# Layer 1 fed by DMA transposes of the scratch rows, with its column sums taken inside block 0

**Profile.** One profiled execution on the slowest core, in us unless ns is written; L12 is line 12 of the kernel. 1 busy time (PEld: TensorE's weight loads), 2 busy tenths in 40 slices (PEclk: granted clock), 3 DMA queues, 4 the chain that ended last, 5 costly groups with the idle time before them and its releaser, 6 DMA issues.

```text
span 2598.0 us, 54987 instructions
## 1 busy us (share of the span) xinstructions
PE 2474.8 (95%) x20063; PEld 1538.0 (59%) x20190; DVE 2344.6 (90%) x4181; ACT 1442.8 (56%) x1953; POOL 156.7 (6%) x69
## 2 busy tenths in 40 slices
PE   6799899999999999988999999999999999999998
PEld 6555454545454545545666666666666666666665
DVE  6989798888888888877999999999999999999998
ACT  2777676767676767754444444444444444444444
POOL 1000000000000000000000000000000000000000
PEclk9999999999999999999999999999999999999999
DMA  7588787878787887844000000000000000000000
GB/s 243 189 271 290 252 286 255 287 259 289 260 285 264 281 279 270 287 134 129 1 8 8 4 4 8 8 4 4 8 8 4 4 8 8 4 4 8 8 5 9
DMA packets 192141, 320.60 MB, mean 123 GB/s; under 512 B 6374, under 2 KB 55846, under 8 KB 192038
## 3 DMA queue, kind: packets, MB, share of 16 engines
q1 hardware_dynamic: 188710, 306.44, 35.3%
q0 software_dynamic: 3328, 12.58, 1.5%
HBM read 302.19 MB, written 16.81 MB: 123 GB/s over the span
## 4 chain that ended last, share of the span: by engine, by line
issue 55%; DVE 0%; POOL 0%; ACT 0%; POOLq 0%; ACTq 0%
POOL rstd L1122 0%; ACT result L1100 0%; POOLq L1120 0%; DVE y L581 0%; POOL rstd L644 0%; DVE stats L545 0%; ACTq L888 0%; DVE mv L553 0%; DVE inv L574 0%; DVE ident L1126 0%; DVE ve L558 0%; DVE shift L1211 0%; DVE y L579 0%; POOL rnorm L646 0%; DVE ones L1127 0%
## 5 line engine op out<-in xcount | busy, mean ns | idle before, releaser
L1080 ACT ACTIVATE exps<-scores,beta_shift,beta_scale 128x1024 f32<-128x1024 f32 x512 | 616.9, 1207 | 705.5 <-PE scores L1017 626.6
L789 ACT ACTIVATE upper<-f_row,f2big 128x512 bf16<-128x512 f32 x1024 | 657.2, 713 | 318.1 <-PE acc L748 314.3
L1034 PE MATMUL acc<-mov,wts 128*128 128x257 f16 (+1 forms) x4096 | 749.6, 275 | 6.1 <-DVE low L1178 4.6
L1017 PE MATMUL scores<-xnt 128*128 (+1 forms) x3072 | 746.7, 379 | 0.0
L1036 PE MATMUL acc<-mov,low 128*128 128x129 f16 (+1 forms) x4096 | 719.5, 222 | 0.0
L1170 DVE TENSOR_TENSOR wts<-exps,mask 128x1024 f32<-128x1024 f32 x512 | 619.8, 1221 | 41.6 <-ACT exps L1080 36.1
L748 PE MATMUL acc<-upper,xw 128*128 128x512 bf16 x1922 | 588.9, 383 | 60.9 <-DVE lower L845 48.1
L1178 DVE TENSOR_TENSOR low<-wts 128x1024 bf16<-128x1024 f32 x512 | 619.2, 1220 | 0.0
L748 PE MATMUL acc<-lower,xw 128*128 128x512 bf16 x2047 | 616.0, 383 | 0.1
L1034 PEld LDWEIGHTS acc<-mov,wts 128*128 128x128 bf16 x4096 | 404.7, 99 | 131.8 <-issue 33.3
L1036 PEld LDWEIGHTS acc<-mov,low 128*128 128x128 bf16 x4096 | 405.2, 99 | 54.6
(11 more groups left out here) (121 smaller groups left out, 763.2 us busy)
## 6 DMA issues: line engine op xcount, KB each, us to landing
stage<-in_adj SPq DMA_DIRECT2D x256, 1024.0 KB, 5.4
x_scratch<-x_flat SPq DMA_DIRECT2D x16, 768.0 KB, 6.4
space<-in_L_gnn_inlayer POOLq DMA_DIRECT2D x8, 1024.0 KB, 10.9
f_row<-f_scratch SPq DMA_DIRECT2D x16, 256.0 KB, 5.2
x_blk<-in_x SPq DMA_DIRECT2D x16, 256.0 KB, 5.6
wts<-x_scratch SPq DMA_DIRECT2D x8, 512.0 KB, 6.7
mov<-x_scratch SPq DMA_DIRECT2D x8, 512.0 KB, 6.7
x_blk<-x_scratch SPq DMA_DIRECT2D x16, 256.0 KB, 2.8
```

The costliest lines, as they stand in the source:

```text
L789: ins = nc.scalar.activation(upper[:, g % UR, j * BLK:(j + 1) * BLK], f1_row[:, par, :], ACT.Relu, bias=f2big[:, jt:jt + 1], scale=BIG)
L1017: mm = nc.tensor.matmul(scores[:, slot, j, :], xnt[:, left, ds((g * GJ + j) * P, P)], xnt[:, right, ds(b * BLK, BLK)], start=(m == 0), sto ...
L1034: nc.tensor.matmul(acc[:, i, 0:M1N], wts_hi[:, at + 1:at + 2 * P:2], mov[:, g * GJ + j, ONE:M1], start=False, stop=False, skip_group_check ...
L1080: nc.scalar.activation(exps[:, g % 2, :], scores[:, g % 2, :, :].rearrange("p j i -> p (j i)"), ACT.Exp, bias=beta_shift[:, 0:1], scale=be ...
```

**Starting point.**

| | before |
|---|---|
| median of 3 runs (lowest to highest) | 2598.46 us (2598.45 to 2599.21) |
| the profiled execution, its time and its span | 2599.82 us, 2598.0 us |
| mean granted TensorE clock | 0.989 |
| TensorE matmul busy | 2474.8 us (95%) |
| VectorE busy | 2344.6 us (90%) |
| ScalarE busy | 1442.8 us (56%) |
| GpSimd busy | 156.7 us (6%) |

**Computes.**

```python
# layer 0
x = _layernorm(x + _L0_gnn_ref(x, inlayer2, adj, W1, w2, b2, w3, b3))
# layer 1
norm2 = jnp.linalg.norm(x, axis=1, keepdims=True)
cos = beta[0] * (x @ x.T) / (norm2 @ norm2.T + 1e-07)
masked = cos + (1.0 - adj) * -1000000000.0
P = jax.nn.softmax(masked, axis=1)
x = _layernorm(x + P @ x)
```

**Patch.** The rows of a block are read from the scratch by a DMA that transposes them straight into `xnt`, 512 rows at a time (256 KB), in place of a plain load, a matmul against the identity and two copies. Transposes and loads of `mov` alternate on one queue. TensorE makes scores as soon as their block is there. The column sums move into block 0, behind its 25th step, in columns 257 to 384 of two accumulators, as 128 matmuls of 128 columns in place of 64 of 257; TensorE waits for VectorE to have read them. In block 0 alone the uniform term is added in the last step. The row norms of layer 0's last block come ahead of all exponentials and masks. Block 0 is written out, outside of the loop over blocks.

```diff
--- before.py
+++ after.py
@@ -80,6 +80,7 @@
     f1_blocks = f1_dram.rearrange("(b t) p -> b (t p)", t=TB)
     xs_dram = nc.dram_tensor("x1_scratch", (N, XR), F32, kind="Internal").ap()
     xs_rows = xs_dram.rearrange("(t p) d -> p t d", p=P)
+    xn_blocks = xs_dram.bitcast(F16).rearrange("(b r) d -> b r d", b=NB)[:, :, 4 * D:6 * D]
 
     with ExitStack() as whole:
         def keep(name, shape, dtype):
@@ -148,7 +149,7 @@
             prepare(nc, adj_rows, bits, x_rows, in2_rows, w1, w2, b2, w3, b3, beta, ident_d, powers_d, f1_dram, f1_blocks,
                     ident, mhalf, beta_scale, beta_shift, t, f)
             layer0(nc, adj_rows, x_rows, f1_blocks, bits, ident, mhalf, xs_rows, t, f)
-        layer1(nc, xs_rows, out_rows, bits, ident, mhalf, beta_scale, beta_shift, f)
+        layer1(nc, xs_rows, xn_blocks, out_rows, bits, mhalf, beta_scale, beta_shift, f)
 
 
 def slot_before(g):
@@ -881,10 +882,9 @@
             gather_sums(NB - 1)
 
 
-def layer1(nc, xs_rows, out_rows, bits, ident, mhalf, beta_scale, beta_shift, f):
-    TT = 4
-    TL = 2 * TT
-    LS = 4
+def layer1(nc, xs_rows, xn_blocks, out_rows, bits, mhalf, beta_scale, beta_shift, f):
+    TL = 8
+    LOADS = JT // TL
     with ExitStack() as ctx:
         def sb(name, shape, dtype):
             return ctx.enter_context(nc.sbuf_tensor(name, shape, dtype))
@@ -892,7 +892,6 @@
         def sem(name):
             return ctx.enter_context(nc.semaphore(name))
 
-        ident16 = sb("ident16", [P, P], F16)
         ones16 = sb("ones16", [P, P], BF16)
         mov_flat = sb("mov1", [P, JT * M1], F16)
         xnt = sb("xnt", [P, 2, N], F16)
@@ -921,15 +920,9 @@
         mov = mov_flat[:, :].rearrange("p (j m) -> p j m", m=M1)
         mov_rows = mov_flat[:, :].bitcast(F32).rearrange("p (j m) -> p j m", m=M1 // 2)
 
-        xn_rows = wts[:, :].rearrange("p (t d) -> p t d", d=D)
-        xn_in = wts[:, :].bitcast(F16).rearrange("p (t d) -> p t d", d=2 * D)
-
-        s_mov = [sem(f"s_mov_{k}") for k in range(JT // TL)]
+        s_mov = [sem(f"s_mov_{k}") for k in range(LOADS)]
         s_one = sem("s_one")
-        s_xn = [sem(f"s_xn_{k}") for k in range(LS)]
-        s_turn = sem("s_turn")
-        s_thi = sem("s_thi")
-        s_tlo = sem("s_tlo")
+        s_xn = [sem(f"s_xn_{k}") for k in range(NB)]
         s_cs = sem("s_cs1")
         s_tiny = sem("s_tiny")
         s_scores = sem("s_scores")
@@ -950,19 +943,24 @@
 
         @block.sync
         def _(sp):
-            for k in range(JT // TL):
-                if k == JT // TL - 1:
-
-                    sp.wait_ge(f["s_st"], 16 * (NB + 1))
-
-                wait(sp, s_turn, 2 * (k - LS + 1))
-                at = k % LS * TL
-                sp.dma_start(xn_rows[:, at:at + TL, :], xs_rows[:, k * TL:(k + 1) * TL, 2 * D:3 * D])\
-                    .then_inc(s_xn[k % LS], 16)
+            def turn_block(k):
+
+                sp.dma_start_transpose(xnt[:, :, k * BLK:(k + 1) * BLK], xn_blocks[k]).then_inc(s_xn[k], 16)
+
+            def load_mov(k):
+
                 sp.dma_start(mov_rows[:, k * TL:(k + 1) * TL, HI // 2:M1 // 2],
                              xs_rows[:, k * TL:(k + 1) * TL, D:2 * D]).then_inc(s_mov[k], 16)
-                if k == LS:
-                    store_x1(nc, sp, f, xs_rows, NB - 1)
+
+            for k in range(LOADS - 1):
+                turn_block(2 * k)
+                turn_block(2 * k + 1)
+                load_mov(k)
+            turn_block(NB - 2)
+            store_x1(nc, sp, f, xs_rows, NB - 1)
+            sp.wait_ge(f["s_st"], 16 * (NB + 1))
+            turn_block(NB - 1)
+            load_mov(LOADS - 1)
 
             def load_x1(b):
 
@@ -985,29 +983,14 @@
         def _(pe):
 
 
-            pe.wait_ge(s_one, 1)
-            for k in range(JT // TT):
-                load = k // 2
-                if k % 2 == 0:
-                    pe.wait_ge(s_xn[load % LS], (load // LS + 1) * 16)
-
-                wait(pe, s_thi, k - 1)
-                wait(pe, s_tlo, k - 1)
-                for half in range(2):
-                    for i in range(TT):
-                        mm = nc.tensor.matmul(scores[:, k % 2, half, i * P:(i + 1) * P],
-                                              xn_in[:, load % LS * TL + k % 2 * TT + i, half * D:(half + 1) * D],
-                                              ident16[:, :],
-                                              start=True, stop=True, skip_group_check=True)
-                mm.then_inc(s_turn, 1)
-                if k % 2 == 1:
-                    pe.wait_ge(s_mov[load], 16)
-                    for j in range(load * TL, (load + 1) * TL):
-                        mm = nc.tensor.matmul(acc[0:1, 0, 0:M1N], ones16[:, 0:1], mov[:, j, ONE:M1],
-                                              start=(j == 0), stop=(j == JT - 1), skip_group_check=True)
-            mm.then_inc(s_cs, 1)
-            pe.wait_ge(s_thi, JT // TT)
-            pe.wait_ge(s_tlo, JT // TT)
+            def add_up():
+
+                for j in range(JT):
+                    for half in range(2):
+                        mm = nc.tensor.matmul(acc[0:1, half, M1N:M1N + D], ones16[:, 0:1],
+                                              mov[:, j, HI + half * D:HI + half * D + D], start=False,
+                                              stop=(j == JT - 1), skip_group_check=True)
+                mm.then_inc(s_cs, 1)
 
             def make_scores(b, g, slot, n):
 
@@ -1020,19 +1003,21 @@
                                               start=(m == 0), stop=(m == 2))
                 mm.then_inc(s_scores, 1)
 
-            def weigh(b, g, q, first=False, end=False):
+            def weigh(b, g, q, first=False, end=False, early=False):
                 pe.wait_ge(s_low, b * NG + g + 1)
                 for i in range(TB):
                     if first:
 
                         pe.wait_ge(s_open, b * TB + i + 1)
+                    if end if early else first:
                         for n, row in enumerate((tiny_hi, tiny_lo)):
                             nc.tensor.matmul(acc[:, i, 0:M1N], ones16[0:1, :], row[:, :],
-                                             start=(n == 0), stop=False, skip_group_check=True)
+                                             start=(not early and n == 0), stop=False, skip_group_check=True)
                     for j in range(GJ):
                         at = 2 * (((q % MR) * GJ + j) * BLK + i * P)
                         nc.tensor.matmul(acc[:, i, 0:M1N], wts_hi[:, at + 1:at + 2 * P:2],
-                                         mov[:, g * GJ + j, ONE:M1], start=False, stop=False, skip_group_check=True)
+                                         mov[:, g * GJ + j, ONE:M1], start=(early and first and j == 0), stop=False,
+                                         skip_group_check=True)
                         mm = nc.tensor.matmul(acc[:, i, 0:XA], low[:, q % MR, j, i * P:(i + 1) * P],
                                               mov[:, g * GJ + j, ONE:LO], start=False, stop=False, skip_group_check=True)
                     if end and i < TB - 1:
@@ -1054,24 +1039,33 @@
                     chunk(c, False, False)
                 chunk(NC - 1, False, True)
 
+            pe.wait_ge(s_one, 1)
             for g in range(AHEAD):
+                if g % 2 == 0:
+                    pe.wait_ge(s_xn[g // 2], 16)
                 make_scores(0, g, g % 2, g)
-            pe.wait_ge(s_tiny, 1)
-            with pe.Fori(0, NB - 1) as b:
+            for g in range(NG):
+                if g * GJ % TL == 0:
+                    pe.wait_ge(s_mov[g * GJ // TL], 16)
+                if g == NG - 1:
+                    pe.wait_ge(s_tiny, 1)
+                weigh(0, g, g % CG, g == 0, g == NG - 1, True)
+                if g == NG - CG:
+                    pe.wait_ge(s_mov[LOADS - 1], 16)
+                    add_up()
+                    pe.wait_ge(s_cs, 2)
+                ahead = g + AHEAD
+                if ahead < NG and ahead % 2 == 0:
+                    pe.wait_ge(s_xn[ahead // 2], 16)
+                make_scores(ahead // NG, ahead % NG, ahead % 2, ahead)
+            with pe.Fori(1, NB - 1) as b:
                 block_sums(b, False)
             block_sums(NB - 1, True)
 
         @block.scalar
         def _(act):
-            for k in range(JT // TT):
-
-                if k == 2:
-                    x1_high(nc, act, f, NB - 1)
-                if k == 3:
-                    xn_high(nc, act, f, NB - 1)
-                act.wait_ge(s_turn, k + 1)
-                nc.scalar.activation(xnt[:, 0, k * TT * P:(k + 1) * TT * P], scores[:, k % 2, 0, :],
-                                     ACT.Copy).then_inc(s_thi, 1)
+            x1_high(nc, act, f, NB - 1)
+            xn_high(nc, act, f, NB - 1)
 
             def make_exps(b, g):
                 act.wait_ge(s_scores, b * NG + g + 1)
@@ -1123,7 +1117,6 @@
 
         @block.vector
         def _(dve):
-            nc.vector.tensor_copy(ident16[:, :], ident[:, :])
```

(29 more changed lines are left out.)

**Outcome.** The kernel now needs 0.59% less time.

| | before | after |
|---|---|---|
| median (lowest to highest) | 2598.84 us (2598.45 to 2599.49), 4 runs | 2583.41 us (2581.27 to 2586.16), 4 runs |
| ratio to before, 95% interval | 1 | 0.9941 [0.9924, 0.9958] |
| the profiled execution, its time and its span | 2599.82 us, 2598.0 us | 2584.64 us, 2582.8 us |
| mean granted TensorE clock | 0.989 | 0.990 |
| TensorE matmul busy | 2474.8 us | 2465.5 us |

The change takes 15.4 us off, 0.6%. The interval in microseconds is 11 to 20 (0.0042 and 0.0076 of 2598.84).

The account below looks back on a forecast made before the run. The prediction took a prologue to bound layer 1's start, with TensorE full from 1203 on. It summed -23 (earlier start) + 8.7 (column sums) + 1 (cold start) = -13, so 2585.5 us, between 2579 and 2600.

Parts of the forecast that it names:

- Where the start was put: Layer 1's start: the last block's row norms bind, first weighted sum near 1179.5, 23 us earlier.
- What was added: Column sums inside block 0: 128 sums of 128 columns, 7.7 us, and about 1 us for VectorE's answer, TensorE idle.
- The term that was off: TensorE's cold start, put with the column sums added in block 0: may cost 1 us more.
- the 23 forecast: Layer 1's prologue: the first weighted sum comes 23 us earlier, entered as -23 in the sum.
- 8.7: Block 0: column-sum matmuls and VectorE's answer together, entered as +8.7 us in the sum.
- The risk: Layer 1's transposing queue: at 8 us per transpose TensorE stands still before its column sums, about 2640 us; slower 0.15.

**Why the prediction was right.**

**Main cause.** Layer 1 no longer waits for all its rows. Before, its sixteen loads of 512 KB took 31 us, and TensorE waited for them until the last (0.62 us ahead of its last column sums at 1194.92); only then came the first scores. Now these start when the first 512 transposed rows are there, and the first weighted sum comes 14.85 us behind layer 1's first DMA issue instead of 38.42. That is 23.57 us. Block 0, where TensorE is full, now has the column sums in it and takes 8.13 us back: it takes 94.37 us instead of 86.24 in three other kernels with this block 0. (In the profiled execution of the change itself it took 96.03, as TensorE's clock was down in its first sums.) The difference, 15.4 us, is the measured one: 2598.84 to 2583.41 us, ratio 0.9941 [0.9924, 0.9958]. That they agree to a tenth is chance, since whole runs scatter by 5 us. Two experiments bear the cause out. With all loads awaited before the first scores the kernel took 2620.80 us, 37.4 us more. With the rows turned on TensorE again, all ahead of the first scores, and everything else as changed, it took 2603.45 us, none of the gain left. In both, about 2.4 us come from TensorE's lower clock behind the longer stop, and in both the last block's way out to the scratch and back stands ahead of all scores, so these are prices of starting late as a whole and not of the transposes alone.

**Where the start was put.** The prediction said that once scores need only the first block, the last block's row norms on VectorE bind, and the first sum comes 23 us earlier, near 1179.5 for a layer that starts at 1164.12, that is 15.4 us behind the first issue. Measured: 14.85 us. The trace shows VectorE going from the last row-norm step at 1171.63 through mask (1.70 us), two weight tiles (2.36) and the low part (1.22) without a gap. With each transpose held until the one before had landed, the first sum still came 14.85 us behind the first issue.

**What was added.** It said that column sums are paid in full: 7.7 us of matmuls and 1 us for VectorE's answer. Measured: 7.41 and 0.51. With 2 of the 128 matmuls left, the stop was 7.13 us shorter and the median 7.5 us lower (2575.89 us). 128 matmuls in 7.41 us are 56.6 ns from start to start ((7.41 less the 0.22 of one) over 127). The Trainium skill, "TensorE: Matmul & The Clock Gate", section "Wait — 56ns, not 53.3ns?", gives 55.6 ns for 128 columns at the upper clock; the trace agrees within 2%.

**The term that was off.** It added 1 us for a cold start, that is for TensorE at its lower clock after it has stood still. The lower clock came in every changed kernel, but its cost was no fixed 1 us. In the profiled execution of the change the first 12 score matmuls, behind 5.99 us without one, took 4.92 us (granted clock 0.55) and the next 12 took 2.75 us (1.00); this cost nothing, as VectorE was still at the row norms: two more kernels reached their first sum in 14.86 and 14.85 us too, the second with both groups of scores mostly at the lower clock (0.67 and 0.64). Then its first sums, behind a gap of 2.06 us, ran at 0.61, and this cost 1.66 us. The kernel with 2 of the 128 column-sum matmuls left, which does the same work up to there behind the same gap (2.07 us), had a clock of 1.00 in these sums and lost nothing; nor did the one with its transposes held back. Where 24 score matmuls came right behind a stop and everything waited for them, in the kernel that turned all rows on TensorE first and in the one that awaited all loads, they took 8.04 and 8.05 us (0.66 and 0.67) in place of 5.53 (1.00), and the loss was about 2.4 us (estimate: 9.02 us from the first scores to the first sum, less the 6.64 of before). So what a cold start costs depends on what waits for TensorE then, and on the execution.

The predicted 2585.5 us lies 2 us above the median, inside the spread of the runs: the start came 0.6 us better than the 23 forecast, block 0 cost 8.13 us and not 8.7, and the 1 us is not in every execution. That the number came so near is in part luck, as the end of layer 0 alone moves by 5 us from one profiled execution to the next.

**The risk.** It said that the queue may take 4.2 us for each 256 KB transpose before TensorE, reaching the column sums near 1247, would stand still. TensorE reached them at 1244.14, and behind its first scores it never waited for a transposed block. From 1171.73 to 1194.34 the queue issued five rounds of two transposes and one 512 KB load, 4.52 us each; before, a round of two plain loads of 512 KB took 3.2 us (1165.17 to 1174.87, three rounds), so one load 1.6, and a transpose about 1.5 us (estimate). That is about 180 GB/s, against some 325 for plain loads. The Trainium skill, "DMA: Bandwidth & Descriptors", section "Latency and other measured facts", gives 261 GB/s for transposes with a non-contiguous middle dimension; what this trace gives, with other loads in between, is lower. The last load was issued at 1202.21, 42 us before it was needed, and issuing it 20.6 us later left the time at 2583.79 us.

**What stays open.** Whether TensorE could turn the rows block by block, just ahead of their scores, with the same gain was not tried: the experiment that put the turning back put it back for all rows at once. And 0.2 us of block 0 (8.13 less 7.93) is not placed. Layer 0, which is the same code in all six kernels, ended between 1161.26 and 1166.34 in their profiled executions. That range of 5 us is as wide as the spread of the changed kernel's runs, so the median of its four runs is good to a few microseconds, as its interval says.

**What to carry to other kernels.**

At the border between two layers, look for the last piece that goes through HBM and for who waits for it: if the second layer can begin on the other pieces, a transposing queue that is nearly twice as slow as a plain one still wins, because only its first block has to be there at the start, and here even that one was not what the first sum waited for. Work that is moved out of the prologue into a stretch where its engine is full is paid to the microsecond; set it against what the earlier start gives. And cut both traces at the same milestones (first issue, first sum, next block): here three kernels agreed to 0.01 us in the way to the first sum, and three in block 0, where whole runs scatter by 5, and the one stretch that did not agree showed a clock that had fallen.

**What the runs showed of the hardware.**

A DMA transpose of 512 rows of 512 bytes landed in 3.4 us (median) when each was held until the one before had landed, with loads of `mov` between them, and in 4.6 us without this wait. Issued back to back it cost about 1.5 us (estimate, from the rounds above). As bulk transport it was the slower way: the last load of layer 1 was issued 39.4 us behind the first with transposes (1162.79 to 1202.21) and 24.1 us with plain loads (1164.12 to 1188.18). About 4 us of the 39.4 are a wait for the store of layer 0's last block (issued at 1196.29, the next transpose at 1200.94); the plain queue issued without a pause.

TensorE's clock right behind a short gap is not the same in every execution. Two kernels ran the same work from layer 1's first issue to the first sum, in 14.85 and 14.86 us, with 2.06 and 2.07 us without a matmul at its end. Over the next 4.4 us one was granted 0.61, the other 1.00, which made 1.66 us between them.
